# State space embedding in front of a fused transformer: the low powers become the stationary operand, in 32-column products

**Profiler page.** One profiled execution on the slowest core, in us unless ns is written; L12 is line 12 of the kernel. 1 busy time (PEld: TensorE's weight loads), 2 busy tenths in 40 slices (PEclk: granted clock), 3 DMA queues, 4 the chain that ended last, 5 costly groups with the idle time before them and its releaser, 6 DMA issues. The chain is left out here.

```text
span 2613.6 us, 48449 instructions
## 1 busy us (share of the span) xinstructions
PE 2153.6 (82%) x14076; PEld 1829.5 (70%) x14077; DVE 1407.4 (54%) x2738; ACT 880.0 (34%) x1751; POOL 791.2 (30%) x595
## 2 busy tenths in 40 slices
PE   3047875439999999999999999999962898599998
PEld 1046354329898998898988989989951666488854
DVE  8963555615556565465564655655535466443322
ACT  1023132413333333333333333433322444253322
POOL 6330300040432453234423532344023201117133
PEclk9555887669999999999999999999985999699999
DMA  2000803221321332223212322232123000004332
GB/s 74 0 0 23 241 0 143 72 56 34 82 67 54 78 80 68 64 66 80 73 54 71 80 67 69 66 80 78 44 60 108 17 1 1 5 1 159 113 113 82
DMA packets 168189, 171.67 MB, mean 66 GB/s; under 512 B 75006, under 2 KB 152294, under 8 KB 166346
## 3 DMA queue, kind: packets, MB, share of 16 engines
q1 hardware_dynamic: 89320, 115.17, 14.0%
q0 software_dynamic: 78656, 53.66, 8.8%
HBM read 93.64 MB, written 75.65 MB: 65 GB/s over the span
## 5 line engine op out<-in xcount | busy, mean ns | idle before, releaser
L1167 PE MATMUL mo_ps<-mo_w_hi,mo_g_hi 128*128 x1536 | 464.7, 303 | 7.4 <-DVE mo_y L1441 7.4
L1433 DVE TENSOR_TENSOR mo_g_lo<-mo_ps,mo_g_hi 128x512 fp32r<-128x512 f32 x384 | 265.6, 692 | 370.3 <-ACT mo_g_hi L1243 370.1
L1068 POOL DMA_INDIRECT mx_sorted<-h,mo_place x192 | 259.7, 1353 | 644.6 <-issue 528.7
L1167 PE MATMUL mo_ps<-mo_w_lo,mo_g_hi 128*128 x1536 | 433.5, 282 | 0.0
L1167 PE MATMUL mo_ps<-mo_w_hi,mo_g_lo 128*128 x1536 | 433.1, 282 | 0.0
L1238 ACT ACTIVATE mo_g<-mo_g 128x512 f32<-128x512 f32 x384 | 242.7, 632 | 527.5 <-DVE mo_g L1428 522.2
L1428 DVE TENSOR_TENSOR mo_g<-mo_ps,mo_b 128x512 f32<-128x512 f32 x384 | 265.1, 690 | 224.0 <-PE mo_ps L1149 216.0
L1080 POOL DMA_INDIRECT mo_y_rows<-my_sorted,mo_place x168 | 231.0, 1375 | 367.7 <-issue 285.8
L1149 PE MATMUL mo_ps<-mo_w_hi,mo_x_hi 128*128 x768 | 305.4, 398 | 7.9 <-issue 6.9
L1149 PE MATMUL mo_ps<-mo_w_hi,mo_x_lo 128*128 x768 | 304.6, 397 | 0.0
L1149 PE MATMUL mo_ps<-mo_w_lo,mo_x_hi 128*128 x768 | 301.8, 393 | 0.0
(11 more groups left out here) (385 smaller groups left out, 3453.7 us busy)
## 6 DMA issues: line engine op xcount, KB each, us to landing
mo_x<-mx_sorted SPq DMA_DIRECT2D x192, 128.0 KB
my_sorted<-mo_y SPq DMA_DIRECT2D x192, 128.0 KB
mo_w_lo<-in_mo_w_dram SPq DMA_DIRECT2D x4, 2048.0 KB, 14.9
mx_sorted<-la_zeros SPq DMA_DIRECT2D x2, 3072.0 KB, 15.1
x_sorted<-la_zeros SPq DMA_DIRECT2D x1, 4626.0 KB, 38.0
ex_x<-x_sorted SPq DMA_DIRECT2D x36, 128.5 KB, 2.2
h_sorted<-la_zeros SPq DMA_DIRECT2D x1, 4608.0 KB, 40.2
ex_h_rows<-h_sorted SPq DMA_DIRECT2D x36, 128.0 KB, 2.1
```

Source lines behind the costliest of these rows:

```text
L1068: gp.indirect_dma_start(x_sorted[grp], bass.IndirectOffsetOnAxis(ap=place[:, grp, k, t:t + 1].bitcast(U32), axis=0), row_of(grp, t), None) ...
L1167: mm = pe.matmul(ps[:, Y, 256 * s:256 * s + D], gs[:, hf, 128 * f:128 * f + 128], w2[part][:, ds(e, 1), HF * hf + f, :].rearrange("p o d - ...
L1433: v.tensor_tensor(g_lo[:, hf, :], ps[:, TURN + hf, :], g_hi[:, hf, :].bitcast(F32), ALU.subtract).then_inc(lo_ok, 1)
```

**Old kernel.**

| what | value |
|---|---|
| time, median of 3 runs | 2617.24 us (2612.75 to 2617.27) |
| the profiled execution | 2615.53 us, span 2613.6 us, mean granted TensorE clock 0.901 |
| PE / PEld busy | 2153.6 us (82%) / 1829.5 us (70%) |
| DVE / ACT / POOL busy | 1407.4 (54%) / 880.0 (34%) / 791.2 us (30%) |
| the embedding's block | from the start to 242 us |

**Reference program.**

```python
def _L0_tok_ref(log_dt, inv_A_real, A_imag, B_ri, C_ri, L):      # H = 256, N = 64, L = 256; C_ri comes from x
    dt = jnp.exp(log_dt)
    A = -jnp.exp(inv_A_real) + 1j * A_imag
    B = B_ri[..., 0] + 1j * B_ri[..., 1]
    C = C_ri[..., 0] + 1j * C_ri[..., 1]
    dtA = A * dt[:, None]
    dA = (1.0 + dtA / 2) / (1.0 - dtA / 2)
    C_term = C * B[None]
    log_dA = jnp.log(dA)
    V = jnp.exp(log_dA[:, :, None] * jnp.arange(L))
    K = 2.0 * jnp.einsum('chn,hnl->chl', C_term, V).real
```

**Modification.**

- The products are turned round and cut: 32 columns of `z_low` (strided, read in place) are stationary and 32 columns of `left` (4 sequences x 8 high powers of one channel, read in place) move. Each channel takes two products, one for each half of the sequences; two channels, 111 apart, and the two halves go to four groups of 32 PSUM partitions. There are 512 such products in place of 256.
- ScalarE's staging copy is gone. Ten fills of PSUM, of up to 64 products, rotate over all eight banks; ScalarE and VectorE take turns storing them.
- VectorE makes all of `left`, without GpSimd.
- The transposes take 128 x 111 blocks (and 64 x 34 for the last channels), in four rounds by pair of sequences, and ScalarE writes all rows to `h`; VectorE takes the statistics of six tiles after each round, and `normalise` uses them.
- The parameters come in 2 loads in place of 10.
- `wait_if(eng, sem, count)` waits when `count` is 1 or more, and does nothing otherwise.

```diff
@@ -23,8 +23,8 @@
 KC = D // 128
 MODES = 64
 NA, NB = 8, 32
-CA = B * NA
-HG = 16
+CH = B // 2
+CA = CH * NA
 CUT = (0, 5000, 10000, 50257)
 TXT_AT = SSM_ROWS - (NCH - 1) * CHUNK
 HEADS, DH = 16, 16
...
@@ -106,8 +106,8 @@
 
         z_swap = pool_ram[:, 2 * B * D:].rearrange("p (b h) -> p b h", h=D)
 
-        prod = pool_ram[0:CA].rearrange("p (h b) -> p h b", b=NB)
-        left_h = sb("left_h", [128, 2, HG, CA])
+        PAIRS, ONES = CHUNK, D - 2 * CHUNK
+        prod = pool_ram[:, 0:(PAIRS + ONES) * CA].rearrange("p (i n) -> p i n", n=CA)
         z_low = sb("z_low", [128, NB, D])
         left = sb("left", [128, B, NA, D])
         ct_im = sb("ct_im", [128, B, D])
@@ -117,12 +117,10 @@
         sq = sb("sq", [128, 5, 2, D])
         sign = sb("sign", [128, 1])
         loaded, params = sem("ssm_loaded"), sem("ssm_params")
-        dve, pool = sem("ssm_dve"), sem("ssm_pool")
-        left_done = sem("ssm_left")
-        staged, multiplied, stored = sem("ssm_staged"), sem("ssm_multiplied"), sem("ssm_stored")
-        turned, kept_even, kept_odd = sem("ssm_turned"), sem("ssm_kept_even"), sem("ssm_kept_odd")
-        product = ctx.enter_context(nc.psum_tensor("ssm_product", [128, 2, HG, NB], F32))
-        rows_ps = ctx.enter_context(nc.psum_tensor("ssm_rows", [128, 2, 8, CA], F32))
+        dve, left_part, left_done = sem("ssm_dve"), sem("ssm_left_part"), sem("ssm_left")
+        multiplied, kept_even, kept_odd = sem("ssm_multiplied"), sem("ssm_kept_even"), sem("ssm_kept_odd")
+        turned, placed_rows, stats_ok = sem("ssm_turned"), sem("ssm_placed_rows"), sem("ssm_stats_ok")
+        ps = ctx.enter_context(nc.psum_tensor("ssm_ps", [128, 8, 512], F32))
         NBAND = len(CUT) - 1
         col = (0, 256, 320, 384)
...
@@ -132,14 +130,13 @@
         inside = sb("txt_inside", [TXT_ROWS, NBAND, B])
         below = sb("txt_below", [TXT_ROWS, NBAND, B])
 
-        txt_room = left_h[:].rearrange("p s h c -> p (s h c)")
+        txt_room = sb("txt_room", [128, KT * D + 2 * KT * TXT_ROWS])
         txt_w = txt_room[:, 0:KT * D].rearrange("p (k d) -> p k d", k=KT)
         emb_t = txt_room[:, KT * D:KT * D + 2 * KT * TXT_ROWS].rearrange("p (s n) -> p s n", s=2)
         ct_room = ct_im[0:TXT_ROWS].rearrange("p c h -> p (c h)")
         emb = ct_room[:, 0:SLOTS * col[-1]].rearrange("p (s n) -> p s n", s=SLOTS)
         res = ct_room[:, SLOTS * col[-1]:SLOTS * col[-1] + 2 * D].rearrange("p (s d) -> p s d", s=2)
-        turn_ps = ctx.enter_context(nc.psum_tensor("txt_turn", [128, 2, 512], F32))
-        out_ps = ctx.enter_context(nc.psum_tensor("txt_out", [128, 2, 512], F32))
+        turn_ps, out_ps = ps[:, 4:6], ps[:, 6:8]
         t_loaded, w_loaded, rows_known = sem("txt_loaded"), sem("txt_wloaded"), sem("txt_rows_known")
         gathered = [sem(f"txt_gathered{n}") for n in range(SLOTS)]
@@ -149,28 +146,35 @@
 
         scratch = left[:].rearrange("p c a h -> p (c a) h")
 
-        turns = [(j, g) for g in range(NB // 8) for j in range(NCH)]
-
-        def rows_of(j):
-            return min(CHUNK, D - j * CHUNK)
-
-        def row_in(n, j):
-            return rows_ps[0:rows_of(j), n % 2].rearrange("p b (c a) -> p c a b", a=NA)
-
-        def row_out(j, g):
-            out = h[0:rows_of(j)].rearrange("p (c j) (a b) -> p j c a b", j=NCH, b=NB)
-            return out[:, j, :, :, 8 * g:8 * g + 8]
+        PER_BANK = 512 // CA
+        fills = [(at, min(PER_BANK, PAIRS - at)) for at in range(0, PAIRS, PER_BANK)]
+        fills += [(at, min(PER_BANK, PAIRS + ONES - at)) for at in range(PAIRS, PAIRS + ONES, PER_BANK)]
+
+        def channels(i):
+            return (i, CHUNK + i) if i < PAIRS else (2 * CHUNK + i - PAIRS,)
+
+        def sides(at):
+            return 128 if at < PAIRS else 2 * NB
+
+        def fill(n):
+            at, count = fills[n]
+            return ps[0:sides(at), n % 8, 0:count * CA].rearrange("p (i n) -> p i n", n=CA)
+
+        def kept_fill(n):
+            at, count = fills[n]
+            return prod[0:sides(at), at:at + count, :]
+
+        row_out = h[:].rearrange("p (f c j) (a b) -> p j c f a b", f=2, j=NCH, b=NB)
+        AS = NA // 2
+
+        def turn_bank(c, part):
+            return 2 + 3 * (c % 2) + part
 
         @block.sync
         def _(sp):
             sp.dma_start(tokens[:], io["x_txt"]).then_inc(t_loaded, 16)
             for half in range(2):
-                rows = slice(64 * half, 64 * half + 64)
-                sp.dma_start(par[rows, 0, :], io["log_dt"].rearrange("(o h) -> o h", o=1).broadcast_to([64, D])).then_inc(params, 16)
-                sp.dma_start(par[rows, 1, :], io["inv_A_real"]).then_inc(params, 16)
-                sp.dma_start(par[rows, 2, :], io["A_imag"]).then_inc(params, 16)
-                sp.dma_start(par[rows, 3, :], io["B_ri"][0]).then_inc(params, 16)
-                sp.dma_start(par[rows, 4, :], io["B_ri"][1]).then_inc(params, 16)
+                sp.dma_start(par[64 * half:64 * half + 64], io["par"]).then_inc(params, 16)
             sp.dma_start(sign[:], io["sign"]).then_inc(params, 16)
             sp.dma_start(ssm_x[:, 0], io["x"].rearrange("r n c h -> (r n) c h")).then_inc(loaded, 16)
@@ -192,22 +196,23 @@
                 if b >= 2:
                     act.wait_ge(placed[b % 2], b // 2 * 16)
                 nc.scalar.copy(res[:, b % 2, :], out_ps[0:TXT_ROWS, b % 2, 0:D]).then_inc(res_ok, 1)
-            act.wait_ge(left_done, NA)
-            with act.Fori(0, D // HG // 2) as i:
-                for p in range(2):
-
-                    act.wait_ge(multiplied, i * 2 + p + 1)
-                    nc.scalar.copy(left_h[:, p].rearrange("p h c -> p c h"),
-                                   scratch[:, :, ds(i * 2 * HG + p * HG, HG)]).then_inc(staged, 1)
-            for n, (j, g) in enumerate(turns):
-                if n % 2:
-                    act.wait_ge(turned, n + 1)
-                    nc.scalar.copy(row_out(j, g), row_in(n, j)).then_inc(kept_odd, 1)
+            for n in range(0, len(fills), 2):
+                act.wait_ge(multiplied, n + 1)
+                nc.scalar.copy(kept_fill(n), fill(n)).then_inc(kept_even, 1)
+            for c in range(CH):
+                for part in range(2):
+                    act.wait_ge(turned, c * 3 + part + 1)
+                    for j in range(2):
+                        ins = nc.scalar.copy(row_out[0:CHUNK, j, c, :, AS * part:AS * part + AS, :],
+                                             ps[0:CHUNK, turn_bank(c, part), :].rearrange("p (a j f b) -> p j f a b", a=AS, j=2, f=2)[:, j])
+                    ins.then_inc(placed_rows, 1)
+                act.wait_ge(turned, c * 3 + 3)
+                nc.scalar.copy(row_out[0:ONES, 2, c, :, :, :],
+                               ps[0:ONES, turn_bank(c, 2), :].rearrange("p (a f b) -> p f a b", f=2, b=NB)).then_inc(placed_rows, 1)
 
         @block.vector
         def _(v):
             c = Chain(v, dve)
-            v.sem_inc(stored, 2)
 
             def tt(out, a, b, op):
                 c.step(v.tensor_tensor(out, a, b, op))
...
 
             dt, ea, t2, t3, ur, ui = (tmp[:, k, :] for k in range(6))
-            v.wait_ge(params, 16 * 11)
+            v.wait_ge(params, 16 * 3)
...
@@ -318,28 +323,30 @@
             tt(ct_im[:], ct_im[:], left[:, :, 2, :], ALU.add)
             c.wait()
 
+            def add_part(a):
+                v.wait_ge(left_part, 2 * a)
+                v.tensor_tensor(left[:, :, a, :], left[:, :, a, :], ssm_x[:, a % 2], ALU.add).then_inc(left_done, 1)
+
             for a in range(1, NA):
-                wr = w_hi[:, 0, a:a + 1, :].broadcast_to([128, B, D])
-                if a == 1:
-
-                    v.sem_inc(left_done, 1)
-                tt(left[:, :, a, :], left[:, :, 0, :], wr, ALU.mult)
-                c.wait()
-                v.wait_ge(pool, a)
-                v.tensor_tensor(left[:, :, a, :], left[:, :, a, :], ssm_x[:, a % 2], ALU.add).then_inc(left_done, 1)
-            v.wait_ge(left_done, NA)
-            with v.Fori(0, D // HG // 2) as i:
-                for p in range(2):
-                    v.wait_ge(multiplied, i * 2 + p + 3)
-                    v.tensor_copy(prod[:, ds(i * 2 * HG + p * HG, HG), :], product[0:CA, p]).then_inc(stored, 1)
-            for n, (j, g) in enumerate(turns):
-                if n % 2 == 0:
-                    v.wait_ge(turned, n + 1)
-                    v.tensor_copy(row_out(j, g), row_in(n, j)).then_inc(kept_even, 1)
+                wr, wi = (w_hi[:, part, a:a + 1, :].broadcast_to([128, B, D]) for part in range(2))
+                wait_if(v, left_done, a - 2)
+                v.tensor_tensor(left[:, :, a, :], left[:, :, 0, :], wr, ALU.mult).then_inc(left_part, 1)
+                v.tensor_tensor(ssm_x[:, a % 2], ct_im[:], wi, ALU.mult).then_inc(left_part, 1)
+                if a >= 2:
+                    add_part(a - 1)
+            add_part(NA - 1)
+            for n in range(1, len(fills), 2):
+                v.wait_ge(multiplied, n + 1)
```

(67 more changed lines are left out.)

**Estimate beforehand.** The embedding stage was taken as one serial line on the path to the end, its savings arriving undiminished: -13 - 2 - 4 - 9 - 1 - 14 = -43, so 2574 us, range 2552 to 2611.

**After the run.** Run time went down by 2.6%.

| | before | after |
|---|---|---|
| time, median | 2614.99 us (4 runs, 2608.54 to 2617.27) | 2544.89 us (4 runs, 2544.11 to 2546.12) |
| ratio | | 0.9736, 95% interval 0.9717 to 0.9756 |
| span of the profiled execution | 2613.6 us | 2542.8 us |
| mean granted TensorE clock | 0.901 | 0.915 |

The kernel is 70.1 us faster. The forecast was 2574 us with a range from 2552 to 2611, so the direction was right and the gain came out 1.7 times as large as the 41 us that the forecast meant against this median.

A forecast was written before the change was run, and what follows sets the result against it.

The forecast's parts named there:

- the left operand: Embedding stage: VectorE does all three operations of seven steps, 48 us where 61 us are spent now, -13 us.
- staging and statistics: Embedding stage: staging copy before the first product goes, -2 us; only the last six statistics stay exposed, -9 us.
- the products: Embedding stage's TensorE products: 1024 records, four column groups overlapping about twofold, 42 us against 56.5, -14 us; the open term.
- the clock: TensorE during the new products: stays at 0.5, as through the whole product stage before.
- the transposes: Embedding stage, TensorE transposes after the products: about -1 us.
- the start: Parameter loads: eight fewer, spaced 0.64 us, let VectorE's first work on the parameters start some 4 us earlier, -4 us.
- nothing changes behind the stage: Code after the embedding stage: the stage's savings should reach the end undiminished; no term of its own.

**Why the prediction was wrong in size, and what made the gain.**

**The main cause.** The kernel is 70.1 us faster. The largest single saving, 22.7 us, is in the product stage, and it comes from where the products write. The 512 products of 32 columns go in turn to four groups of 32 PSUM partitions, and each leaves two records in the trace, of which one then starts every 28 ns. With the same products ordered so that 16 in a row stay in one group, at a clock of 1.0 in nearly all of both stages, the product stage took 65.9 us in place of 33.4 and the kernel 2581.9 us in place of 2544.9 (38 us by the ratios to the kernel before). In that order the new form is slower than the old one's 56.5 us: twice as many records, at 64 ns each. Only the interleaving makes it 28 ns. Alternating two groups gave 53.6 us. Records of several products are in flight in either order; why the array starts the next one sooner in another group was not shown.

The clock, which rose from 0.5 to 1.0 under the new products, is not the cause. In the run that gave one operation back to GpSimd the first 5.5 us of the products ran at 0.5 with a record every 28.5 ns, and those behind it at 1.0 with one every 28.1 ns.

The other large parts are VectorE building the left operand alone and the statistics taken behind each quarter of the rows. Giving one operation back to GpSimd made the first product 14.1 us later and the kernel 18 us slower; moving the statistics back made the first moment 9.4 us later and the kernel 16 us slower. The three totals (38, 18 and 16 us) are each uncertain by about 7 us and contain differences in code that no run touched. They need not add up to 70.1 us, since the first is counted from an order that is slower than the old form.

**Right: the left operand.** The prediction priced it at -13, from 2.28 us for an operation alone; the step sequence went from 61.2 to 47.0 us, -14.2. A step of the old form was 8.70 us: VectorE's multiply of 2.28, then GpSimd's multiply and VectorE's add, both shown as 6.47 us. Between VectorE's multiply at 118.79 us and its add at 121.11 us stands, in the kernel before:

```profile
118.95 6.47 POOL L410 TENSOR_TENSOR pool_ram<-ct_im,w_hi 128x2048 f32<-128x2048 f32 x1 [2.23 <-DVE left L329]
```

The trace fits one engine waiting for the other. GpSimd's multiply is issued 0.16 us behind VectorE's and ends 4.35 us after VectorE's does, and VectorE's add ends 2.16 us after GpSimd's multiply, about as long as an add takes alone. On VectorE the same multiply costs 2.28 us, less than the 4.35 us that GpSimd's adds to the step. The Trainium skill, "SBUF — State Buffer", section "Who interferes with whom", says that a VectorE instruction with two SBUF inputs contends with a GpSimd instruction that reads SBUF; by that rule, the trace agrees.

**Right: staging and statistics.** -2 for the staging copy (2.3 measured). The statistics were priced at -9; the run that moved them back started the moments 9.4 us later.

**Right in kind, too small: the products.** This is the first step that failed. The prediction put 75 ns for a record when the groups take turns, 77 us in all, then an overlap of about two, 42 us, -14. Measured: 64 ns and 65.9 us in turns, 33.4 us interleaved, 22.7 us saved to the first transpose. The overlap was 1.97 over the stage, so the twofold guess held; the 42 us allowed for only 1.83. The serial price was too high. It took a nanosecond off for each of 32 stationary columns, from transposes at clock 0.5, so 32 of the old record's 107 ns. The new record is 43 ns cheaper, and not by the clock: it took 65 ns also in 3.4 us at 0.5.

The Trainium skill, "TensorE: Matmul & The Clock Gate", Part 3, gives 2.38 times for three column tiles of 512 moving columns. Here four tiles of 32 moving columns gave 64 against 28 ns, 2.3 times, so this case agrees roughly with the page, though with four tiles.

**Wrong, and nearly without effect: the clock.** The prediction said that the clock stays at 0.5, since it stood at 0.5 through the old product stage with TensorE busy all the time. It rose to 1.0, 2.2 us after the first of the new products, and stayed there for 34 us. Where the new products ran at 0.5 their pace was the same, so no gain of theirs is seen in it. The old 64-column form does gain from it, with 70 ns between records in place of 107, but it doesn't keep it: started at 1.0 after 46 products of the identity, it was back at 0.5 within 2.4 us, and the kernel was not faster (2614.9 us, ratio 1.0013, 1.0003 to 1.0024). The gain from the clock that a run does show is in the transposes, about 2 us (see there).

**Too small: the transposes.** -1 was forecast. From the first transpose to the first moment it was 28.3 and is 13.0 us, -15.4, against -10 for transposes and statistics together. The statistics are 10.0 us of it (from the last row to the first moment, 12.4 and 2.4 us) and the transposes 5.4. 32 transposes of 128x111 and 32 of 64x34 took 10.3 us of TensorE, in place of 96 in 17.4 us, and ScalarE's copies of one round overlap the transposes of the next. The clock stood at 0.83 on average there. In the run that held the copies out of PSUM back until eight fills were complete it stood at 0.5 throughout, and from the first transpose to the first moment it was 14.9 us in place of 13.0.

**Too large: the start.** -4 was forecast for the parameter loads. VectorE's first operation on them came 3.0 us earlier, and the first step of the left operand 1.9 us earlier.

**Wrong: nothing changes behind the stage.** This is the second step that failed, and the larger one. The prediction let the savings of the stage reach the end as they were and had no term for the code behind it. 12.5 us more were saved behind the first product of the linear attention, in code that was not touched. 5.3 us of it is one loop of 24 statistics there. Before:

```profile
411.39 0.43 DVE L417 BATCH_NORM_STATS2 la_stats<-la_out  x1 [0.63 <-issue]
412.10 0.43 DVE L417 BATCH_NORM_STATS2 la_stats<-la_out  x1 [0.28 <-issue]
412.81 0.43 DVE L417 BATCH_NORM_STATS2 la_stats<-la_out  x1 [0.28 <-issue]
```

After:

```profile
349.19 11.73 DVE L424 BATCH_NORM_STATS2 la_stats<-la_out  x24 [1.81 <-ACT la_out L761]
```

The instruction takes 0.43 us in both, but one comes every 0.71 us before and every 0.49 us after. It was 0.71 in both kernels that have the old VectorE program (the one before, and the same with TensorE warmed by 46 products), and 0.49 in all others, also with the statistics or the GpSimd operation put back. So it goes with VectorE's program and not with the data or the clock; what in the program does it was not isolated. 2.9 us more lie in the linear attention ahead of that loop (137.4 and 134.5 us from its first product to the last use of its state), and they go with the granted clock, which averaged 0.88 there before and 0.90 after. In the changed kernel with the copies out of PSUM held back it averaged 0.88 again and the same stretch took 137.1 us; the old kernel with TensorE warmed had 0.90 and 134.0 us. Of the remaining 4.3 us a part may be scatter: the expert mixture alone, with the same code, took from 1364 to 1371 us in the eight profiles. From the linear attention's first product to the end it is 2341.7 and 2340.8 us in the two kernels with the old VectorE program, and from 2329.2 to 2335.6 us in the six with the new one, so the two sets are 5.2 to 12.5 us apart, and the changed kernel shows the most of all.

**Which step decides.** Of the 28 us between -43 and the span's -70.8, the untouched code behind the stage is 12.5, the products are 9, the transposes and statistics 5, and the rest cancel but for 1. The forecast had the mechanism, different groups overlapping about twofold. It had the price of a record too high and counted everything behind the stage as unchanged.

**What to carry to other kernels.**

When products fill only a part of the array's columns, send neighbouring products to different groups of 32 output partitions: the same work took 33.4 us interleaved over four groups, 53.6 over two and 65.9 one group after another. Don't carry the clock seen in one form of a stage over to another form, and ask how much each form depends on it: the old products took 107 ns a record at 0.5 and 70 at 1.0, the new ones 28 at both. Before moving an elementwise step with SBUF inputs to GpSimd to relieve VectorE, add up both engines' times; here a step shared by both took 8.70 us and VectorE alone 6.73.

**What the runs showed of the hardware that was not expected.**

- While TensorE ran interleaved products, copies of 128x512 out of other PSUM banks took 3.9 us on ScalarE and 3.8 us on VectorE on average, against 0.62 and 0.69 us with the same products one group at a time; with two groups they took 2.7 us. The products did not slow down for it: eight fills in 29.0 us without copies and 29.5 us with them.
- The last 136 records, of products with one channel and so two groups, came 58 ns apart in the changed kernel and also in the run with two alternating groups, where the others came 51 ns apart.
- The old product form lost a clock of 1.0 within 2.4 us of its first product while TensorE was busy throughout. Under the new one the clock rose 2.2, 4.2 and 5.5 us after the first product in three runs.
- The new form's pace was the same at either clock: 28.5 and 28.1 ns a record with four groups, 52 and 51 with two, 65 and 66 with one at a time.
- One and the same loop on VectorE ran at 0.71 or 0.49 us a turn, depending on VectorE's program around it.
